# Expert blocks of a routed layer: planned during the attention for three of four chunks, and the side work of both attentions placed anew

## The chip, the cores and the metric

The kernel runs on one core of one Trainium2 chip. The metric is the time of one execution on the device, in microseconds (us). A core has five engines, each of which takes its own instructions in order: TensorE (PE, matmuls; its weight loads are shown as PEld), VectorE (DVE), ScalarE (ACT), GpSimd (POOL) and SyncE (SP, which here only issues DMAs). They wait for each other by semaphores. SBUF is the on-chip memory, PSUM the eight banks into which PE writes.

## The reference, cut to what matters

Two layers work on one sequence of S = 2048 tokens of 128 numbers; each is an attention with 16 heads of 8 and a routed feed-forward part, each behind a layer norm that a vector modulates. In layer 0 the scores get a bias by distance and the feed-forward part sends each token to the two best of 8 experts, beside two shared experts that see every token:

```python
def _L0_ffn_ref(x, rW, rb, W1, b1, W2, b2, sW1, sb1, sW2, sb2):
    xf = x.reshape(-1, D)
    sh = _gelu(jnp.einsum('td,sdh->sth', xf, sW1) + sb1[:, None, :])
    shared = (jnp.einsum('sth,shd->std', sh, sW2) + sb2[:, None, :]).mean(axis=0)
    gates = xf @ rW + rb
    topk_vals, topk_idx = jax.lax.top_k(gates, TOP_K)
    topk_probs = jax.nn.softmax(topk_vals, axis=-1)
    ...
    h = _gelu(jnp.einsum('td,edh->eth', xf, W1) + b1[:, None, :])
    y = jnp.einsum('eth,ehd->etd', h, W2) + b2[:, None, :]
    moe = jnp.einsum('te,etd->td', w, y)
    return (shared + moe).reshape(B, L, D)
# layer 1, attention: k and v come from a latent of 32; scores are clipped and decay with distance
scores = jnp.einsum('bhqd,bhkd->bhqk', qh, kh) * scale
decay = jnp.exp(-LAMBDA_DECAY * TIME_STEP * jnp.abs(idx[:, None] - idx[None, :]))
attn = softmax(clip(scores) * decay)
```

Hidden widths are 512 (layer 0) and 128 (layer 1, eight experts, computed for every token). All is float32.

## The kernel before, in words

The 2048 tokens are 16 tiles of 128 (NT) or 4 chunks of 512 (NC, four tiles each).

**An attention** (`fast(L)` on each engine) is 16 blocks b = (chunk of queries qc, group of four heads g). A block has 16 key tiles by 4 heads = 64 items, an item being a 128x512 piece of scores. Three items make a slot (SL = 3), so a layer has 342 slots. In slot s PE makes the scores of three items in three PSUM banks (banks 0 to 5, two slots deep), ACT takes the exponential of all three in one instruction (L901) into a ring of five slots, and PE multiplies the tiles that were finished three slots ago (LAG = 3) by the values (L1192), into bank 6, where the 16 tiles of a block add up. About three slots of four carry such values. After a block DVE copies bank 6 out (L1758), and until then PE may not begin the next block's values. In layer 0 DVE multiplies the probabilities near the diagonal by tables of the bias (`bands`, L1745) after the exponential; the tables `tb` are loaded for each block by SP (L562), after the bands of the block before. In layer 1 DVE multiplies the scores on the diagonal ahead of the exponential (`diagonals`, L1752), so ACT waits for DVE there; and queries and keys exist in two versions, each made by DVE in three operations (scale L1595, round L1575, rest L1572).

**Side work** rides in the slots: `turn` (transpose a finished block's output and normalise it), `q` and `k` (queries and keys of a later block), and for a finished chunk `aoT`, `out`, `ln`, `lnT` (output projection, residual, layer norm, transposed into hT). The class `Plan` writes by hand into which slot each step goes: the slots f without values. One list serves both layers. PE runs a step behind the slot's values, DVE behind the slot's bands or diagonals, and all steps share PSUM bank 7: each waits until DVE has read the one before. The last chunk's steps come behind the attention.

**Between the attentions** (573 to 849 us) PE computes the gates of all tokens (L1311), DVE picks the two best experts (`top2`) and plans: it counts tokens per expert (`rank`, two small matmuls), gives every token-expert pair a row, expert by expert in blocks of 128 rows, at most NBLK = 39 blocks, and each block its expert. POOL scatters the normed rows to DRAM (`hs`) with 32 indirect DMAs (L802), meanwhile PE and ACT do the shared experts (`hidden0` L1321, `output0` L1332, Gelu L952). Then the blocks run: SP loads rows in groups of four blocks, POOL gathers each block's weights, 514 KB, from the DRAM copy `wcat` into a ring of RW = 5 (L808; it waits until the block five before is done), PE does `turn_rows` (L1356), `hidden_block` (L1366) and `output_block` (L1374), ACT the Gelu (L959), DVE scales (L2050), SP stores to `ys`. Then POOL gathers the result rows (L817, 32 DMAs), DVE adds them (`combine`, L2069) and does layer 1's first layer norm, and PE, ACT and DVE start layer 1 chunk by chunk (`layer1_step`, j = 2 to 7, L1023 to L1090 and L1033). Its last step j = 7 waits on PE until DVE has read the maximum of j = 6, and that stands behind the making of the keys.

SP issues all weight loads in one run at the beginning (L528, layer 0's shared experts, 17 DMAs that make `wcat`, the 2.5 MB of zeros for `hs`, layer 1's projections), and only then enters the loop that loads the bias tables of blocks 1 to 15.

## Time and profile before

| | us |
|---|---|
| median of 3 runs | 1549.95 (1548.42 to 1556.43) |
| profiled execution | 1543.32 |
| its span | 1541.6 |
| attention 0, first to last exponential | 61 to 573 |
| between the attentions | 573 to 849 |
| attention 1, first to last exponential | 849 to 1374 |
| behind it (layer 1's feed-forward part) | 1374 to 1541.6 |

Of the span, PE was busy 1314.0 us (85%), ACT 1069.9 (69%), DVE 604.9 (39%), POOL 137.9 (9%). A busy share is a mean over stages with different limits. In an attention ACT has the highest load of exponentials and the time is its busy time plus its gaps, so one reads the gaps and what ended them. Between the attentions every stage has another limit; there one follows the chain of waits.

### The profile page before, as it was taken

How to read it: one execution, taken by the hardware profiler on the slowest of the kernel's cores; microseconds unless marked ns; L12 is line 12 of the kernel's file. 1: busy time of each engine (PE TensorE's matmuls, PEld its weight loads, DVE VectorE, ACT ScalarE, POOL GpSimd, SP SyncE). 2: the span in 40 equal slices, each digit the busy share in tenths (PEclk: the TensorE clock that was granted, in tenths of full speed). 3: DMA queues.
4: the chain of work that ended last, by engine and by line, in shares of the span. 5: the costliest groups of instructions: out<-in, count | busy, mean ns of one | idle time of the engine just before them, and what ended most of it. 6: DMA issues, size and time to landing. Idle time of an engine off the chain costs nothing.

```text
span 1541.6 us, 20825 instructions
## 1 busy us (share of the span) xinstructions
PE 1314.0 (85%) x8332; PEld 473.9 (31%) x8336; DVE 604.9 (39%) x1477; ACT 1069.9 (69%) x976; POOL 137.9 (9%) x156
## 2 busy tenths in 40 slices
PE   5759998999998987979665889989998889979996
PEld 4212222222222225779522222222222222223222
DVE  6435534335334334012475566252232224223336
ACT  2558998999998982335211877989988889963131
POOL 2221000000000000744440000000000000000000
PEclk8789999999999997989766888999998999987578
DMA  2981211111211110179411000000000000000000
GB/s 69 154 134 41 78 46 42 42 42 42 83 42 42 42 41 2 50 258 309 130 31 31 1 1 1 1 1 1 1 1 1 1 1 1 1 0 1 0 1 27
DMA packets 63361, 69.17 MB, mean 45 GB/s; under 512 B 12560, under 2 KB 55659, under 8 KB 63260
## 3 DMA queue, kind: packets, MB, share of 16 engines
q1 hardware_dynamic: 55596, 43.05, 11.1%
q0 software_dynamic: 7664, 24.73, 4.8%
q8 instruction: 68, 1.11, 0.3%
q14 instruction: 33, 0.27, 0.1%
HBM read 59.41 MB, written 12.57 MB: 47 GB/s over the span
## 4 chain that ended last, share of the span: by engine, by line
PE 52%; DVE 14%; issue 13%; ACT 13%; SPq 4%; POOL 2%; DMA 1%; DVEq 0%; ACTq 0%; POOLq 0%
PE ps L1192 18%; ACT sb_pr L901 12%; PE ps L1175 10%; SPq L528 4%; PE ps L1451 3%; PE ps L1366 3%; PE ps L1374 2%; POOL hs L802 2%; DVE sb_pr L1745 2%; PE ps L1114 2%; DVE sb_yb L1595 2%; PE ps L1472 1%; DVE sb_hib L1575 1%; DVE sb_ot L1758 1%; DVE ps L1752 1%
## 5 line engine op out<-in xcount | busy, mean ns | idle before, releaser
L901 ACT ACTIVATE sb_pr<-ps 128x1536 f32<-128x1536 f32 (+1 forms) x684 | 935.8, 1490 | 119.2 <-DVE ps L1752 60.5
L1192 PE MATMUL ps<-sb_pr,sb_vh 128*9 128x512 f32 x3072 | 424.5, 626 | 29.6 <-DVE sb_ot L1758 28.7
L1175 PE MATMUL ps<-sb_qst,sb_kst 32*128 32x512 f32 (+3 forms) x1664 | 280.8, 487 | 32.7 <-ACT sb_pr L901 28.0
L1175 PEld LDWEIGHTS ps<-sb_qst,sb_kst 32*128 32x128 f32 x1664 | 113.8, 191 | 402.2 <-ACT sb_pr L901 360.7
L1745 DVE TENSOR_TENSOR sb_pr<-sb_pr,sb_tb 128x1024 f32<-128x1024 f32 (+7 forms) x108 | 111.5, 1063 | 95.8 <-ACT sb_pr L901 76.8
L1192 PE MATMUL ps<-sb_pr,sb_vlo 128*9 128x512 f32 x1024 | 137.2, 608 | 6.6 <-DVE sb_pr L1745 6.4
L1175 PE MATMUL ps<-sb_qst,sb_kB 32*128 32x512 f32 (+3 forms) x576 | 104.1, 497 | 29.5 <-ACT sb_pr L901 29.0
L1758 DVE COPY sb_ot<-ps 128x512 f32<-128x512 f32 x32 | 22.1, 690 | 215.7 <-PE ps L1192 215.7
L1175 PEld LDWEIGHTS ps<-sb_qst,sb_kB 32*128 32x128 f32 x576 | 42.4, 200 | 188.4 <-ACT sb_pr L901 157.2
L1752 DVE TENSOR_TENSOR ps<-ps,sb_dtri 128x384 f32<-128x384 f32 (+2 forms) x128 | 51.1, 429 | 94.4 <-PE ps L1175 93.7
L1192 PEld LDWEIGHTS ps<-sb_pr,sb_vh 128*9 128x9 f32 x3072 | 46.6, 89 | 126.8 <-issue 97.6
L959 ACT ACTIVATE sb_hb<-ps,sb_wring 128x128 f32<-128x128 f32 x156 | 44.5, 368 | 54.6 <-PE ps L1366 54.6
L802 POOL DMA_INDIRECT hs<-sb_xall,sb_slots x32 | 31.0, 968 | 466.7 <-DVE sb_slots L2026 457.3
L1595 DVE SCALAR_TENSOR_TENSOR sb_yb<-ps,sb_dup 128x512 f32<-128x512 f32 x64 | 44.2, 691 | 68.1 <-PE ps L1114 52.0
L997 ACT ACTIVATE sb_rbuf<-ps 128x512 f32<-128x512 f32 x32 | 19.1, 597 | 60.7 <-PE ps L1451 49.3
L1451 PE MATMUL ps<-sb_contT,sb_w 65*128 65x512 f32 x64 | 51.4, 919 | 0.0
L846 ACT ACTIVATE sb_hT<-ps,sb_mod 128x512 f32<-128x512 f32 x8 | 6.2, 774 | 60.3 <-PE ps L1023 50.0
L1366 PE MATMUL ps<-sb_hTb,sb_wring 128*128 128x128 f32 x312 | 44.0, 286 | 4.1 <-issue 2.0
L2125 DVE TENSOR_TENSOR sb_hbuf<-sb_rbuf,ps 128x512 f32<-128x512 f32 x32 | 21.8, 686 | 57.9 <-PE ps L1459 46.5
L1575 DVE CAST sb_hib<-sb_yb 128x512 fp32r<-128x512 f32 x91 | 41.5, 456 | 3.1
L1374 PE MATMUL ps<-sb_wring,sb_hb 128*128 128x128 f32 x312 | 42.1, 279 | 0.4 <-ACT sb_hb L959 0.4
L1366 PEld LDWEIGHTS ps<-sb_hTb,sb_wring 128*128 128x128 f32 x312 | 39.6, 199 | 6.3 <-issue 3.6
(301 smaller groups left out, 1115.4 us busy)
## 6 DMA issues: line engine op xcount, KB each, us to landing
sb_tb<-relrows SPq DMA_DIRECT2D x32, 768.0 KB, 5.2
hs<-sb_zrow SPq DMA_DIRECT2D x1, 2496.0 KB, 17.4
ys<-sb_ysb SPq DMA_DIRECT2D x39, 64.0 KB, 4.1
sb_hsb<-hs SPq DMA_DIRECT2D x9, 256.0 KB, 6.1
wcat<-in_L_ffn_W_dram SPq DMA_DIRECT2D x1, 2048.0 KB, 11.3
wcat<-in_L_ffn_W_dram SPq DMA_DIRECT2D x8, 256.0 KB, 13.6
sb_x<-in_L_attn_x_dram SPq DMA_DIRECT2D x4, 256.0 KB, 4.7
sb_w<-in_L_ffn_sW_dram SPq DMA_DIRECT2D x4, 256.0 KB
```

Of the source, the lines that this page charges most:

```text
L528: sp.dma_start(dst, src).then_inc(done, 16)
L802: g.indirect_dma_start(hs, bass.IndirectOffsetOnAxis(ap=slots[:, a, k:k + 1], axis=0), xall[:, k, :], None).then_inc(scattered, 16)
L901: a_.activation(probs(L, lo, hi), ps[:, b:b + hi - lo, :], ACT.Exp).then_inc(exp_done[L], 1)
L1175: last = mm(ps[:, n % (SL * SLOTS), lo:hi], keys(v, g)[part, P * kb:P * (kb + 1)], qst[part, b % 2, v, lo:hi], start=True, stop=True)
L1192: last = mm(ps[32 * h:32 * h + VM, 6, :], v_[:, kb, GH * g + h, 0:VM], probs(L, GH * t + h, GH * t + h + 1)[:, 0, :], start=(kb == 0), sto ...
L1366: mm(ps[:, b % 3, P * k:P * (k + 1)], wring[:, b % RW, P * k:P * (k + 1)], hTb[:, q % 2, P * i:P * (i + 1)], start=True, stop=True).then_i ...
L1374: last = mm(ps[:, 3 + b % 2, 0:P], hb[:, b % HB, P * k:P * (k + 1)], wring[:, b % RW, HID0 + D * k:HID0 + D * (k + 1)], start=(k == 0), st ...
L1451: mm(bank(n % 2), w11[:, HID1 * e:HID1 * (e + 1)], contT[:, CW * c:CW * (c + 1)], start=True, stop=True).then_inc(hh_psum, 1)
L1575: link(v.tensor_copy(hib[:], yb[:]))
L1595: return v.scalar_tensor_tensor(yb[:], src, float(np.exp(far if sign else -far)), dup[:, sign, :], ALU.mult, ALU.mult)
L1745: v.tensor_tensor(p_, p_, e_[:, :, P * a:P * (a + n)], ALU.mult).then_inc(fixed[0], 1)
L1752: v.tensor_tensor(s_, s_, dtri[:].unsqueeze(1).to_broadcast([P, hi - lo, P]), ALU.mult)\
```

## The change

Parts, as the code has them:

- **Two plans.** `Plan(L)` makes a list for each layer by a rule: for each block the steps in their order are put into as many slots of the block's window as there are steps, those with the lowest `busy` first: 1 for a slot with values, 2 more for one with bands (layer 0) or with diagonals in it or in the next (layer 1).
- **Two banks in turn.** Values of block b go to bank 6 + b % 2, the side steps meanwhile use the other. Before the values of block b PE waits until DVE has read all side steps of the window before (`PLAN[L].before`), instead of for the copy of the block just finished. Two banks are zeroed at the start of an attention, and PE waits for that ahead of its first scores.
- **Halved steps in layer 1.** `q` and `k` are split into `q`/`q2` and `k`/`k2`, one version each.
- **Gates and plan inside attention 0.** For chunks 0 to 2: `gate`, `top`, `mask` as side steps, then `rank` and four pieces of `plan` in block 13. POOL then scatters 24 DMAs and gathers the first five weights while the attention still runs.
- **The last chunk beside the blocks.** Expert blocks come in two parts: up to 31 of chunks 0 to 2, up to 15 of chunk 3, 46 in all (12 groups of rows for 10). The 14 steps of the last chunk (`aoT` ... `plan`) stand behind blocks 0 to 13; its 8 scatters stand on POOL beside the weights of blocks 20 to 23; the first 16 gathers of results beside the weights of blocks 38 to 45.
- **Shared experts behind the blocks,** in turns with the start of layer 1, and the bias terms (`bias_terms`) as a fifth product within `output0`.
- **Late weight loads.** SP loads the shared experts' weights behind the tables of block 1, layer 1's behind block 2's, `wcat` expert by expert behind those of blocks 3 to 10, the zeros behind block 11's.

```diff
+    def busy(self, s):
+        cost = 1 if s >= LAG and TILES_AT[s - LAG] else 0
+        if self.L == 0:
+            cost += 2 if s and any(banded(t) for t in TILES_AT[s - 1]) else 0
+        else:
+            cost += 2 if diagonal_runs(s) or s + 1 < NSLOT and diagonal_runs(s + 1) else 0
+        return cost
+    def place(self, b, steps):
+        lo, hi = self.window[b]
+        slots = sorted(sorted(range(lo, hi), key=lambda s: (self.busy(s), s))[:len(steps)])
...
 (SP)
                 for b in range(1, NB):
                     sp.wait_ge(fixed[0], fixes_until(NT * b))
                     bias_tables(b % NG)
+                    if b == 1:
+                        load_shared()
+                    elif b == 2:
+                        load_layer1()
+                    elif b < 3 + E0:
+                        scratch_rows(b - 3)
+                    elif b == 3 + E0:
+                        scratch_zeros()
...
 (POOL)
+            pool.wait_ge(slots_ready, 1)
+            for k in range(*TILES[0]):
+                for a in range(2):
+                    spread_rows(k, a)
+            for b in range(NBLK):
+                weights_of(b)
+                if LATE_SPREAD <= b < LATE_SPREAD + TC:
...
+                if FIRST_COLLECT <= b < FIRST_COLLECT + 2 * TC:
...
 (PE, values)
-                    if kb == 0:
-                        pe.wait_ge(acc_copied[L], b + 1)
+                    if kb == 0 and b:
+                        n, m = PLAN[L].before[b]
+                        pe.wait_ge(aux_read[L], n)
...
 (PE, behind the blocks)
             for c in range(NC):
-                for j in range(2, 8):
-                    layer1_step(j, c)
+                if c + 1 < NC:
+                    hidden0(SH0 * (c + 1))
+                output0(c)
+                if c:
+                    layer1_start(c - 1)
+                if c + 1 < NC:
+                    hidden0(SH0 * (c + 1) + 1)
+            layer1_start(NC - 1)
```

**DVE in block 9 of attention 1.** `dtri` are the diagonals, `yb`, `hib`, `qst` one version of the next queries, `ot` the copy of a finished block, `onorm` and `aoc` its `turn`. Before:

```order
919 L1758 COPY sb_ot<-ps 128x512
920 L1657 RECIPROCAL sb_onorm<-ps 128x16
921 L1660 TENSOR_TENSOR sb_aoc<-ps,sb_onorm 128x4x32
922 L1752 TENSOR_TENSOR ps<-ps,sb_dtri 128x128
923 L1752 TENSOR_TENSOR ps<-ps,sb_dtri 128x3x128
924 L1595 SCALAR_TENSOR_TENSOR sb_yb<-ps,sb_dup 128x512
925 L1575 CAST sb_hib<-sb_yb 128x512
926 L1572 SCALAR_TENSOR_TENSOR sb_qst<-sb_hib,sb_sgn,sb_yb 128x512
927 L1595 SCALAR_TENSOR_TENSOR sb_yb<-ps,sb_dup 128x512
928 L1575 CAST sb_hib<-sb_yb 128x512
929 L1572 SCALAR_TENSOR_TENSOR sb_qst<-sb_hib,sb_sgn,sb_yb 128x512
930 L1752 TENSOR_TENSOR ps<-ps,sb_dtri 128x3x128
```

and after:

```order
1030 L1804 TENSOR_TENSOR sb_aoc<-ps,sb_onorm 128x4x32
1031 L1732 SCALAR_TENSOR_TENSOR sb_yb<-ps,sb_dup 128x512
1032 L1712 CAST sb_hib<-sb_yb 128x512
1033 L1709 SCALAR_TENSOR_TENSOR sb_qst<-sb_hib,sb_sgn,sb_yb 128x512
1034 L2003 TENSOR_TENSOR ps<-ps,sb_dtri 128x128
1035 L2003 TENSOR_TENSOR ps<-ps,sb_dtri 128x3x128 x2
1036 L2003 TENSOR_TENSOR ps<-ps,sb_dtri 128x128
1037 L2003 TENSOR_TENSOR ps<-ps,sb_dtri 128x2x128 x2
1038 L2003 TENSOR_TENSOR ps<-ps,sb_dtri 128x128
1039 L2003 TENSOR_TENSOR ps<-ps,sb_dtri 128x3x128
1040 L1732 SCALAR_TENSOR_TENSOR sb_yb<-ps,sb_dup 128x512
```

The six operations on the queries stood between two diagonals; now three stand ahead of all diagonals of the block and three behind.

**POOL from the scatter to the second attention.** Rows to `hs` are the scatter, `wring` the weights of a block, rows from `ys` the gather of results. Before:

```order
71 L793 UNCONDITIONAL_BRANCH
72 L802 DMA hs<-sb_xall,sb_slots 4992x128 x32
73 L808 DMA sb_wring<-wcat,sb_wix 128x1028 x39
74 L817 DMA sb_yg<-ys,sb_slots 128x128 x32
75 L828 TENSOR_LOAD sb_flag
```

and after:

```order
72 L882 DMA hs<-sb_xall,sb_slots 5888x128 x24
73 L888 DMA sb_wring<-wcat,sb_wix 128x1028 x21
74 L882 DMA hs<-sb_xall,sb_slots 5888x128 x2
75 L888 DMA sb_wring<-wcat,sb_wix 128x1028
76 L882 DMA hs<-sb_xall,sb_slots 5888x128 x2
77 L888 DMA sb_wring<-wcat,sb_wix 128x1028
78 L882 DMA hs<-sb_xall,sb_slots 5888x128 x2
79 L888 DMA sb_wring<-wcat,sb_wix 128x1028
80 L882 DMA hs<-sb_xall,sb_slots 5888x128 x2
81 L888 DMA sb_wring<-wcat,sb_wix 128x1028 x15
82 L896 DMA sb_xall<-ys,sb_slots 128x128 x2
83 L888 DMA sb_wring<-wcat,sb_wix 128x1028
```

Pairs of scatters now stand between the weights of blocks 20 to 24, and pairs of gathers between those of blocks 38 to 45 (seven pairs ahead of a weight); 18 gathers are left at the end.

**PE behind the last block.** `wgt` is the transpose of the routing weights, `sb_hT,sb_w` a shared expert's first product, `sb_w,sb_hbuf` its second, and from `sb_xn` to the second `sb_sq,sb_headones` the start of layer 1 for a chunk. Before, the shared experts stood ahead of the blocks, and behind them came:

```order
801 L1374 MATMUL ps<-sb_wring,sb_hb 128x128 x8
802 L1265 MATMUL ps<-sb_ident,sb_wgt 10x128 x16
803 L1347 MATMUL ps<-sb_b,sb_wT 128x128 x16
804 L1023 MATMUL ps<-sb_ident,sb_xn 128x128 x4
805 L1068 MATMUL ps<-sb_hT,sb_wq 128x512
```

and after (the end of chunk 1's shared experts and the start of layer 1 for chunk 0):

```order
827 L1504 MATMUL ps<-sb_w,sb_hbuf0c 128x128 x4
828 L1504 MATMUL ps<-sb_w,sb_hbuf 128x128 x4
829 L1136 MATMUL ps<-sb_ident,sb_xn 128x128 x4
830 L1181 MATMUL ps<-sb_hT,sb_wq 128x512
831 L1182 MATMUL ps<-sb_hT,sb_wk 128x512
832 L1183 MATMUL ps<-sb_hT,sb_wv 128x512
833 L1187 MATMUL ps<-sb_kv,sb_wdn 32x512
834 L1190 MATMUL ps<-sb_lat,sb_wup 128x512
835 L1192 MATMUL ps<-sb_wup,sb_lat 128x128 x4
836 L1198 MATMUL ps<-sb_lat,sb_wupst 128x512
```

On PE's one queue the shared experts and the starts of layer 1 now stand one behind the other, a whole start at a time.

## Rows read from the trace of the kernel before

**Rows 1.** Windows by stage: length, busy time (count) of five engines, clock, DMA.
```profile
core 0: us, PE busy (x) PEld busy (x) DVE busy (x) ACT busy (x) POOL busy (x), PEclk, DMA share, GB/s
61.00:573.00 512.00, 455.27 (x3214) 115.73 (x3212) 200.76 (x314) 468.38 (x342) 22.16 (x16) 0.96 0.22 56
...
664.00:749.00 85.00, 80.47 (x663) 77.98 (x663) 19.05 (x48) 45.56 (x157) 31.98 (x35) 0.95 0.87 289
749.00:849.00 100.00, 57.27 (x162) 27.34 (x163) 62.56 (x194) 13.05 (x23) 30.39 (x32) 0.64 0.14 34
849.00:1374.00 525.00, 472.78 (x3410) 129.07 (x3414) 188.67 (x415) 467.33 (x342) 0.00 (x0) 0.92 0.00 1
```

**Rows 2.** Window of block 1 in attention 0, exponentials (L901) alone.
```profile
92.80:144.10 51.30, 29.90 (x23) 0.80 0.37 107
```

**Rows 3.** Timeline, attention 0: start, length, engine, instruction, idle before and its releaser.
```profile
104.29 20.44 SPq L562 DMA_DIRECT2D sb_tb<-relrows  x4
110.64 1.23 DVE L1745 TENSOR_TENSOR sb_pr<-sb_pr,sb_tb 128x1024 f32<-128x1024 f32 x1 [17.66 <-DMA sb_tb<-relrows]
...
118.98 1.45 ACT L901 ACTIVATE sb_pr<-ps 128x1536 f32<-128x1536 f32 x1 [19.05 <-PE ps L1175]
```

**Rows 4.** Waits of 848 to 1374 us: us in total, times, longest.
```profile
ACT sb_pr L901 <- DVE ps L1752: 60.5, 37, 11.2
```

**Rows 5.** Timeline, block 9 of attention 1.
```profile
1165.42 0.69 DVE L1595 SCALAR_TENSOR_TENSOR sb_yb<-ps,sb_dup 128x512 f32<-128x512 f32 x1 [0.48 <-PE ps L1114]
...
1167.39 0.69 DVE L1595 SCALAR_TENSOR_TENSOR sb_yb<-ps,sb_dup 128x512 f32<-128x512 f32 x1
...
1169.96 2.79 ACT L901 ACTIVATE sb_pr<-ps 128x1536 f32<-128x1536 f32 x2 [3.54 <-DVE ps L1752]
```

**Rows 6.** Timeline, end of attention 0, and chain of waits, first rows for the blocks.
```profile
575.69 0.69 DVE L1758 COPY sb_ot<-ps 128x512 f32<-128x512 f32 x1 [1.17 <-PE ps L1192]
...
659.10 4.77 DMA sb_hsb<-hs
```

**Rows 7.** Timeline of the blocks: first and last Gelu, block 5's weights and product.
```profile
668.18 1.14 ACT L959 ACTIVATE sb_hb<-ps,sb_wring 128x128 f32<-128x128 f32 x4 [19.36 <-PE ps L1366]
...
672.61 0.94 POOL L808 DMA_INDIRECT sb_wring<-wcat,sb_wix  x1 [8.52 <-PE ps L1374]
...
677.97 1.06 PE L1366 MATMUL ps<-sb_hTb,sb_wring 128*128 128x128 f32 x8
...
746.76 1.14 ACT L959 ACTIVATE sb_hb<-ps,sb_wring 128x128 f32<-128x128 f32 x4 [0.65 <-PE ps L1366]
```

**Rows 8.** Groups of POOL, 573 to 849 us: busy, mean ns, idle before.
```profile
L808 POOL DMA_INDIRECT sb_wring<-wcat,sb_wix x39 | 36.6, 939 | 46.6 <-PE ps L1374 45.0 <-issue 1.5
L802 POOL DMA_INDIRECT hs<-sb_xall,sb_slots x32 | 31.0, 968 | 466.7 <-DVE sb_slots L2026 457.3 <-issue 9.4
```

**Rows 9.** Groups of PE, 573 to 664 us: the shared experts.
```profile
L1321 PE MATMUL ps<-sb_hT,sb_w 128*128 128x512 f32 x64 | 30.1, 626 | 0.0
L1332 PE MATMUL ps<-sb_w,sb_hbuf 128*128 128x128 f32 x256 | 29.3, 275 | 0.8 <-ACT sb_hbuf L952 0.8
```

**Rows 10.** Timeline, table load behind the last Gelu.
```profile
747.92 1.28 ACT L962 ACT_TABLE_LOAD   x1
749.21 0.23 ACT L962 ACTIVATE sb_gsm<-sb_gsm 128x16 f32<-128x16 f32 x1
```

**Rows 11.** Timeline, starts of layer 1 by chunk and the first exponential.
```profile
770.48 1.09 PE L1023 MATMUL ps<-sb_ident,sb_xn 128*128 128x128 f32 x4 [9.09 <-issue]
...
809.80 1.06 PE L1023 MATMUL ps<-sb_ident,sb_xn 128*128 128x128 f32 x4
...
827.00 1.06 PE L1023 MATMUL ps<-sb_ident,sb_xn 128*128 128x128 f32 x4
...
843.75 0.59 PE L1033 MATMUL ps<-sb_sq,sb_headones 128*128 128x512 bf16 x1 [4.50 <-DVE sb_nmx L1568]
...
848.90 2.79 ACT L901 ACTIVATE sb_pr<-ps 128x1536 f32<-128x1536 f32 x2 [11.20 <-DVE ps L1752]
```

**Rows 12.** Timeline of DVE, gathered rows added beside POOL's gathers and after them.
```profile
763.18 2.32 DVE L2069 SCALAR_TENSOR_TENSOR sb_x<-sb_yg,sb_gsm,sb_x 128x128 f32<-128x128 f32 x8 [1.06 <-DMA sb_yg<-ys,sb_slots]
...
794.24 2.30 DVE L2069 SCALAR_TENSOR_TENSOR sb_x<-sb_yg,sb_gsm,sb_x 128x128 f32<-128x128 f32 x8
```

732 lines of the change are left out of this document (435 added, 297 removed).

## The prediction, on record before the changed kernel ran

> **What bounds the kernel now.** I read the table of windows first, with one stage in each line. In the two attentions ACT is busy 468.4 of 512.0 us and 467.3 of 525.0 us [rows 1]. Its 342 exponentials a layer don't change, so an attention is their time plus ACT's gaps: 43.6 us in layer 0 and 57.7 in layer 1. Then I asked what ended the gaps. In layer 0 one of them is 19.05 us long, in block 1: the bias tables went out on SP at 104.29, behind all weight loads, DVE's bands waited 17.66 us for them and ACT waited behind DVE [rows 3]. In layer 1 ACT waits 60.5 us for DVE's diagonals, 37 times [rows 4]; the longest, 11.2, is the one before the first exponential [rows 11], so 49.3 lie inside the attention. The timeline shows one: DVE makes two versions of the queries from 1165.42 on, the second begins at 1167.39, so a version is 1.97 us, and ACT stands 3.54 us until the diagonal queued behind them is done [rows 5].
>
> Between the attentions, from 573 to 848.9, no engine bounds all. The blocks run at PE's pace, 80.5 of 85 us busy at a DMA share of 0.87 [rows 1]. The chain before them is scatter and row load, which the shared experts cover. Behind them it is PE, DVE and each other's results, at a mean clock of 0.64 [rows 1]. The profiled execution took 1543.3 us, 1.7 more than its span; the median is 1549.95, so 6.6 us are added at the end.
>
> **Attention 0: −26.6.** With one block's tables issued right behind the bands of the block before, the 19.05 us go. That leaves 24.6 of gaps. Side steps no longer stand in slots with bands, and the copy of a block is not waited for; I estimate that half of the 24.6, about 12, ends. New ones come: in blocks 0 to 2 the rule has more steps than cheap slots, so steps stand in consecutive slots, and the first stands in slot 0; the one bank of side steps makes PE wait for DVE there. I put about 5 on them. 17 remain, 43.6 − 17 = 26.6. Bounds: 6 remain (only the start), or all 24.6 do. The gates and the plan are three steps a chunk and five more in block 13, in slots without values; a step is a few operations under 1 us on a DVE that is busy 201 of 512 us [rows 1], so I price them at nothing, and if that cover were gone at some 5.
>
> **Attention 1: −39.6.** The 49.3 of waits for diagonals go, 57.7 − 49.3 = 8.4 stay. But blocks 0 to 2 have some ten halved steps each, in consecutive slots of about 1.37 us (468.4 / 342), and each takes DVE 1.97 [rows 5]: 10 × 0.6 = 6 a block, less what two slots of scores ahead absorb (2.7), some 3 us × 3 = 10. 18 remain. Bounds: 8 and 35 (each halved step of three blocks bare, and as much for those that lie next to a diagonal). The two banks zeroed at the start, with PE waiting for them, cost +1 (a copy of one bank is 0.69 [rows 6]; 0 to 2).
>
> **The middle: −5.** On the old time line the last copy of a block's values is at 575.69 [rows 6]. Now the scatter of chunks 0 to 2 begins some 51 slots before that, 70 us; its 24 DMAs at a pitch of (31.0 + 9.4) / 32 = 1.26 [rows 8] need 30. So only the copy, its turn and constants stand ahead of the row load, 4 us, and from the row load to the first Gelu 659.10 to 668.18 = 9.1 us [rows 6, 7], with a table load of 1.3 [rows 10]: first Gelu of the blocks at 590.1 instead of 668.18. The shared experts, 30.1 + 29.3 us [rows 9], don't vanish, they return below.
> Blocks: 39 took 746.76 − 668.18 = 78.6, 2.07 a block [rows 7]; 46 take 95.2. The 14 late steps put about 4 us of PE work and some waits between them: +5 (0 to 15). POOL is the new term. Block 5's weights were issued at 672.61 and multiplied at 677.97, 5.4 us later [rows 7]: they land just in time, so what delays their issue delays the block. With two scatters or two gathers ahead of them an issue takes 0.94 + 0.3 + 2 × 1.26 = 3.76 us instead of 2.07, +1.7. With each pair POOL loses 1.7 against PE, 4 times for the scatters (6.8) and 7 for the gathers (11.9). 590.1 + 95.2 + 5 + 6.8 + 11.9 = 709.0 for the last Gelu, where it was 746.76.
> Behind it: two changes of ACT's table, 1.28 each [rows 10], 2.6; the first shared units, bare, 5.5 (two of 30.1 / 8 = 3.76, the first partly beside the last block); 16 turned routing weights at 0.275 [rows 9] and a wait, 4.9: 722.0. The other six hidden units are 6 × 3.76 = 22.6, the four outputs 4 × (29.3 / 4 + 0.9 for the bias product) = 32.9. The starts of layer 1: 17.2 us between those of two chunks (809.80, 827.00 [rows 11]), at a clock of 0.64 and PE busy 57% of the time [rows 1]. At full clock a start is between 17.2 × (1 − 0.57 × 0.36) = 13.7 and 17.2; since wide products of the shared experts now stand between the starts, the clock should stay up, and I take 15.1: four are 60.3. That gives 837.8. From the last product of the choice to the first exponential 848.90 − 843.75 = 5.1 [rows 11], and a table load, 1.3: 844.2, against 848.9.
> Late weight loads only move: what SP issues behind the tables of block 1 or later must land ahead of the next block's, hundreds of KB in blocks of 28 us. Nothing, unless the fifth rival holds.
> Layer 1's last stage is not touched: 0.
>
> Sum: 1543.3 − 26.6 − 39.6 + 1 − 5 = 1473.1, and with 6.6 **1480 us** as a median. A measurement of this kernel can tell 0.5%, about 8 us, from no change.
>
> **A rule of the skill on the tables.** The table load took 1.28 us, and ACT's next instruction began at once [rows 10]. The Trainium skill, "ScalarE: Activation LUTs" ("What ACT_TABLE_LOAD costs"), adds a drain of 1.38 us and counts 2.66 for each change of set. By its rule the changes would cost 2.7 more, 1483; the row decides for 1480.
>
> **Rivals.**
> 1. The middle lengthens. If PE waits for DVE within a start (whole starts stand on its queue, j = 7 waits for the maximum) and its clock falls to half again, four starts take 19.7 (half of 809.80 − 770.48) + 3 × 17.2 = 71.3 for 60.3, +11, and late steps each stop the blocks, +10: **1501**. For it speaks the clock of 0.64; against it the shared experts between the starts.
> 2. Packed side steps move the stalls. Diagonal waits go, but waits of PE for the one side bank take their place, and half of 26.6 + 39.6 is kept: +33, **1513**. For it: the 1.97 us of a version above the slot's 1.37; against it: only three blocks a layer are that full.
> 3. POOL's bursts are absorbed by the ring of five weights, −18.7, or the attentions lose nearly all gaps: **1458** with part of either. For it: block 5's issue waited 8.52 for PE [rows 7], and POOL waits 45.0 us in all for PE [rows 8], so there is slack of a kind; against: DMA share 0.87, the weights can't run ahead.
> 4. It doesn't do what it says: the plan of chunks 0 to 2 ends too late, and scatter and row load stand bare behind the attention, 24 × 1.26 = +30: **1510**.
> 5. Slower than before. The place is SP's queue in attention 0: loads of 500 KB and more stand behind each block's tables. If they delay the next tables as the weights of the start did in block 1, each such block pays up to 19.05 [rows 3]. It decides from four blocks on: 4 × 19 = 76 eats the 70 gained, and with five to eight of ten blocks the time is **above 1560**. For it: that block of rows 3, 51.30 us with ACT busy 29.90 [rows 2]. Against it: there the loads were some MB at once at a DMA share of 0.37 [rows 2], while the blocks' stage moved 289 GB/s [rows 1], by which 0.5 MB are 2 us of a block of 28.
> 6. DVE slowed by POOL. The addition of gathered rows has two inputs in SBUF and took 2.32 us beside POOL's gathers and 2.30 after them [rows 12]: no contention to be seen. If POOL's descriptor writing held DVE wherever they now meet (24 scatters in the attention, 16 gathers), up to 12 us: **1492**. The Trainium skill, "GPSIMD Engine Reference" ("Key points"), says that GpSimd shares its SBUF interfaces with VectorE and contends with instructions of two SBUF inputs; by that rule this rival would hold, the row speaks against it.
>
> **How the numbers follow.** Forecast 0.60, rival 1 0.15, rival 2 0.12, rival 3 0.07, rival 4 0.02, rival 5 0.02, rival 6 0.02. The likeliest's own range: attentions −8 to +10, middle −10 to +10, together 1465 to 1495. The range reaches to rival 3 below and to rival 1 and most of 2 above, 1455 to 1512; rival 5 and parts of 2 and 3 are out. Faster by over 0.5%: all but rival 5 and the mixtures next to it, 0.96; within 0.5% 0.02; slower 0.02.
>
> **What the changed profile would show.** ACT's gaps fall to about 17 and 18; none ends on DVE behind the load of `tb` in block 1, and none on a diagonal over 1 us in blocks 8 to 11 of layer 1; those left are in blocks 0 to 2 and end on PE. The scatter of 24 ends before the last exponential. The first Gelu of the blocks comes 14 us behind the last copy, blocks follow at 2.07, but at about 3.8 next to the scatters and gathers. Starts of layer 1 take 15 us at a clock near 1. The first exponential of layer 1 is 32 us earlier, at 817. I am wrong if gaps above 30 us stay in an attention (then rival 2), if a start takes over 17 us (rival 1), or if tables of blocks 2 to 12 are waited for (rival 5).

## The result, and the profile after

The changed kernel took 1485.11 us (median of 4 runs, 1481.79 to 1487.12), the kernel before 1549.18 beside it: a ratio of 0.958, 95% interval 0.954 to 0.963. In a later batch, on another chip it seems, the same two took 1488.45 (6 runs) and 1537.86: 0.968 (0.964 to 0.972). The two intervals don't meet, and it is the kernel before that moved between them (11 us), so the gain is about 3 to 4.5%. The forecast was 1480, 1455 to 1512.

The profiled execution took 1486.0 us, its span 1484.3. The stages of the changed kernel, in the view of windows (columns as in [rows 1]):

```profile
core 0: us, PE busy (x) PEld busy (x) DVE busy (x) ACT busy (x) POOL busy (x), PEclk, DMA share, GB/s
62.20:548.90 486.70, 456.83 (x3243) 118.27 (x3243) 213.86 (x403) 466.65 (x342) 54.41 (x45) 0.98 0.24 76
548.90:823.20 274.30, 211.28 (x1310) 159.69 (x1313) 101.84 (x337) 92.17 (x241) 76.78 (x81) 0.91 0.38 116
823.20:1322.90 499.70, 454.49 (x3410) 124.22 (x3410) 190.12 (x415) 467.68 (x342) 0.00 (x0) 0.97 0.00 1
1322.90:1484.30 161.40, 134.08 (x364) 45.34 (x356) 74.31 (x256) 36.39 (x56) 0.00 (x0) 0.75 0.02 7
```

| us | before | forecast | after | off by |
|---|---|---|---|---|
| start to first exponential | 61.0 | +1 | 62.2 (+1.2) | 0 |
| attention 0 | 512.0 | −26.6 | 486.7 (−25.3) | +1.3 |
| between | 275.9 | −5 | 274.3 (−1.6) | +3.4 |
| attention 1 | 525.0 | −39.6 | 499.6 (−25.4) | +14.2 |
| last stage | 167.7 | 0 | 161.4 (−6.3) | −6.3 |
| span | 1541.6 | −70.2 | 1484.3 (−57.3) | +12.9 |

So the profiled execution lies 12.9 above its forecast of 1473.1. The median is only 5 above 1480, because the 6.6 us between the profiled execution of before and its median, which I carried over, do not exist for the changed kernel (1486.0 against a median of 1485.1). Two errors half cancelled, and a reader should take the 12.9 as the error of the sum.

**Attention 0.** The timeline of the changed kernel, SP and DVE, that answers to [rows 3]:

```profile
77.97 0.92 SPq L611 DMA_DIRECT2D sb_tb<-relrows  x2
78.93 2.21 SPq L577 DMA_DIRECT2D sb_w<-in_L_ffn_sW_dram  x4
...
100.44 1.23 DVE L1996 TENSOR_TENSOR sb_pr<-sb_pr,sb_tb 128x1024 f32<-128x1024 f32 x1 [2.77 <-ACT sb_pr L1007]
```

The tables go out before the loads, and DVE's band waits 2.77 us for ACT, not 17.66 for a DMA. ACT's gaps are 486.7 − 466.7 = 20.0 (forecast 17).

**Attention 1.** Waits of the changed kernel from 823 to 1323 us (total, times, longest), for [rows 4], and its windows of blocks 0 to 2 and 3 to 15:

```profile
ACT sb_pr L1007 <- PE ps L1313: 25.5, 28, 1.4
ACT sb_pr L1007 <- DVE ps L2003: 4.2, 8, 1.5
...
823.20:931.30 108.10, 92.95 (x618) 24.80 (x618) 67.55 (x119) 87.98 (x63) 0.00 (x0) 0.91 0.00 1
931.30:1322.90 391.60, 361.54 (x2792) 99.42 (x2792) 122.57 (x296) 379.70 (x280) 0.00 (x0) 0.99 0.00 1
```

The diagonals' waits are gone, 60.5 us to 4.2. In their place ACT waits for PE, 25.5 us, and 20.1 of the 32.0 us of gaps lie in blocks 0 to 2 (108.1 − 88.0). The prediction had named gaps above 30 us in an attention as its sign of being wrong toward rival 2, and this is one.

**Between.** The last copy of a block is at 551.56 and the first Gelu of the blocks at 566.87, 15.3 later (forecast 14.4). GpSimd had sent its last early scatter at 511.12. Timeline of the changed kernel, GpSimd and ACT near the end of the blocks:

```profile
666.32 0.94 POOL L896 DMA_INDIRECT sb_xall<-ys,sb_slots  x1 [0.30 <-issue]
666.88 1.14 ACT L1058 ACTIVATE sb_hb<-ps,sb_wring 128x128 f32<-128x128 f32 x4 [2.62 <-PE ps L1472]
667.57 0.94 POOL L896 DMA_INDIRECT sb_xall<-ys,sb_slots  x1 [0.30 <-issue]
668.82 0.94 POOL L888 DMA_INDIRECT sb_wring<-wcat,sb_wix  x1 [0.30 <-issue]
670.07 0.94 POOL L896 DMA_INDIRECT sb_xall<-ys,sb_slots  x1 [0.31 <-issue]
670.55 1.14 ACT L1058 ACTIVATE sb_hb<-ps,sb_wring 128x128 f32<-128x128 f32 x4 [2.52 <-PE ps L1472]
...
677.95 1.14 ACT L1058 ACTIVATE sb_hb<-ps,sb_wring 128x128 f32<-128x128 f32 x4 [2.45 <-PE ps L1472]
```

GpSimd never waits here (issue 0.30 only), and blocks follow at 3.67 us: its pace is the blocks' pace. From 566.87 to 677.95 are 111.1 us; the forecast had 118.9. Then PE, the starts of layer 1 in the changed kernel, with the last step of each (L1146) and the first exponential:

```profile
720.89 0.60 PE L1136 MATMUL ps<-sb_ident,sb_xn 128*128 128x128 f32 x4
...
753.14 0.60 PE L1136 MATMUL ps<-sb_ident,sb_xn 128*128 128x128 f32 x4
...
768.60 0.58 PE L1146 MATMUL ps<-sb_sq,sb_headones 128*128 128x512 bf16 x1 [4.82 <-DVE sb_nmx L1705]
...
799.99 0.59 PE L1146 MATMUL ps<-sb_sq,sb_headones 128*128 128x512 bf16 x1 [4.82 <-DVE sb_nmx L1705]
800.36 1.06 PE L1136 MATMUL ps<-sb_ident,sb_xn 128*128 128x128 f32 x4
...
823.22 2.79 ACT L1007 ACTIVATE sb_pr<-ps 128x1536 f32<-128x1536 f32 x2 [1.47 <-DVE ps L2003]
```

PE stands 4.82 us in two of the starts, and 4.50 in the last, until DVE has read the maximum. The granted clock in the four starts was 0.83, 0.76, 0.75 and 0.70, not the "near 1" of the prediction. From the last Gelu to the first exponential are 145.3 us, where the forecast had 844.2 − 709.0 = 135.2.

### The profile page after: what moved, and what is told of

It is laid out like the page before. It is cut to its first block, busy times and chain, and to the rows that moved or that the text cites. A ratio compares the mean times of both kernels' runs of the same rounds, so it can differ in the third digit from the quotient of the medians.

```text
span 1484.3 us, 21235 instructions
## 1 busy us (share of the span) xinstructions
PE 1293.2 (87%) x8454; PEld 471.9 (32%) x8459; DVE 615.0 (41%) x1533; ACT 1078.9 (73%) x1006; POOL 148.8 (10%) x163
## 4 chain that ended last, share of the span: by engine, by line
PE 58%; ACT 15%; issue 13%; DVE 13%; DMA 1%; SPq 0%; DVEq 0%; POOL 0%; ACTq 0%; POOLq 0%
PE ps L1333 19%; ACT sb_pr L1007 13%; PE ps L1313 11%; PE ps L1472 3%; PE ps L1480 3%; PE ps L1588 2%; PE ps L1504 2%; PE ps L1227 2%; PE ps L1490 2%; DVE sb_pr L1996 2%; DVE sb_yb L1732 2%; PE ps L1609 1%; DVE ps L2003 1%; PE ps L1235 1%; DVE sb_hib L1712 1%
## 5 line engine op out<-in xcount | busy, mean ns | idle before, releaser
L1333 PE MATMUL ps<-sb_pr,sb_vh 128*9 128x512 f32 x3072 | 409.7, 606 | 1.5 <-DVE sb_pr L1996 1.3
L1313 PE MATMUL ps<-sb_qst,sb_kst 32*128 32x512 f32 (+3 forms) x1664 | 275.6, 480 | 37.3 <-ACT sb_pr L1007 27.5
L1313 PEld LDWEIGHTS ps<-sb_qst,sb_kst 32*128 32x128 f32 x1664 | 109.6, 185 | 390.8 <-ACT sb_pr L1007 348.2
L1996 DVE TENSOR_TENSOR sb_pr<-sb_pr,sb_tb 128x1024 f32<-128x1024 f32 (+7 forms) x108 | 111.1, 1063 | 78.9 <-ACT sb_pr L1007 77.6
L1313 PE MATMUL ps<-sb_qst,sb_kB 32*128 32x512 f32 (+3 forms) x576 | 103.9, 470 | 22.9 <-ACT sb_pr L1007 22.4
L1058 ACT ACTIVATE sb_hb<-ps,sb_wring 128x128 f32<-128x128 f32 x184 | 52.5, 369 | 59.7 <-PE ps L1472 59.7
L882 POOL DMA_INDIRECT hs<-sb_xall,sb_slots x32 | 34.3, 1071 | 344.0 <-DVE sb_slots L1982 334.6
L1472 PE MATMUL ps<-sb_hTb,sb_wring 128*128 128x128 f32 x368 | 51.5, 284 | 18.3 <-issue 15.5
L1110 ACT ACTIVATE sb_rbuf<-ps 128x512 f32<-128x512 f32 x32 | 19.1, 597 | 57.1 <-PE ps L1588 43.8
L888 POOL DMA_INDIRECT sb_wring<-wcat,sb_wix x46 | 45.0, 978 | 88.7 <-PE ps L1480 82.3
L1472 PEld LDWEIGHTS ps<-sb_hTb,sb_wring 128*128 128x128 f32 x368 | 46.0, 196 | 21.7 <-issue 19.0
L1480 PE MATMUL ps<-sb_wring,sb_hb 128*128 128x128 f32 x368 | 48.7, 275 | 0.5 <-ACT sb_hb L1058 0.5
L2252 DVE TENSOR_TENSOR sb_ysb<-ps,sb_rows 128x128 f32<-128x128 f32 x46 | 13.4, 291 | 79.7 <-PE ps L1480 77.0
L1588 PE MATMUL ps<-sb_contT,sb_w 65*128 65x512 f32 x64 | 45.8, 824 | 0.0
```

The lines of the kernel that those rows point to most:

```text
L882: g.indirect_dma_start(hs, bass.IndirectOffsetOnAxis(ap=slots[:, a, k:k + 1], axis=0), xall[:, k, :], None)\
L888: g.indirect_dma_start(wring[:, b % RW, :], None, wcat, bass.IndirectOffsetOnAxis(ap=wix[:, b:b + 1], axis=0))\
L1058: a_.activation(hb[:, b % HB, P * k:P * (k + 1)], ps[:, b % 3, P * k:P * (k + 1)], ACT.Gelu, bias=wring[:, b % RW, 2 * HID0 + k:2 * HID0 + ...
L1313: last = mm(ps[:, n % (SL * SLOTS), lo:hi], keys(v, g)[part, P * kb:P * (kb + 1)], qst[part, b % 2, v, lo:hi], start=True, stop=True)
L1333: last = mm(ps[32 * h:32 * h + VM, 6 + b % 2, :], v_[:, kb, GH * g + h, 0:VM], probs(L, GH * t + h, GH * t + h + 1)[:, 0, :], start=(kb == ...
L1472: mm(ps[:, b % 3, P * k:P * (k + 1)], wring[:, b % RW, P * k:P * (k + 1)], hTb[:, q % 2, P * i:P * (i + 1)], start=True, stop=True).then_i ...
```

## The experiments

One table for all, read from each trace: "blocks" from the first to the last Gelu instruction, "to L1" from there to the first exponential of layer 1, then attention 1, in it the sum over 1.354 us a slot (the interval of undisturbed exponentials) in blocks 0 to 2, 5 and 8, and the last stage. A wait ahead of a block's first exponential is counted to that block, even if steps of the block before caused it.

| kernel | blocks | to L1 | att. 1 | b0–2 | b5 | b8 | last | span |
|---|---|---|---|---|---|---|---|---|
| before | 79.3 (39) | 101.4 | 525.0 | 19.1 | 7.4 | 5.4 | 167.7 | 1541.6 |
| changed | 111.8 | 144.5 | 499.6 | 22.8 | 0.1 | 5.7 | 161.4 | 1484.3 |
| changed, again | 114.4 | 144.6 | 499.6 | 22.8 | 0.0 | 5.6 | 161.4 | 1487.8 |
| loads_first | 112.1 | 147.1 | 498.1 | 22.9 | 0.0 | 4.1 | 161.9 | 1519.9 |
| pool_relief | 99.0 | 146.1 | 497.1 | 23.3 | 0.0 | 2.6 | 162.9 | 1472.1 |
| j7_late | 114.2 | 135.4 | 502.4 | 28.6 | 0.1 | 2.6 | 162.9 | 1482.3 |
| read_both | 117.0 | 145.0 | 492.2 | 18.6 | −0.1 | 2.5 | 165.5 | 1488.6 |
| kept_busy | 113.4 | 145.7 | 496.7 | 22.9 | 0.0 | 2.6 | 160.7 | 1483.7 |
| one_slot | 113.4 | 146.2 | 509.6 | 32.6 | 1.1 | 2.6 | 165.3 | 1499.7 |
| starts_together | 113.1 | 148.8 | 498.0 | 22.8 | 0.1 | 4.1 | 161.9 | 1490.8 |
| spaced | 112.9 | 145.0 | 497.9 | 12.9 | 6.8 | 4.1 | 162.0 | 1481.4 |
| all_four | 102.7 | 136.9 | 492.7 | 13.7 | 7.2 | 2.5 | 159.1 | 1456.7 |
| without_j7 | 99.2 | 145.9 | 494.7 | 16.3 | 6.7 | 2.5 | 162.6 | 1472.0 |
| early_norm | 99.3 | 136.9 | 489.7 | 16.2 | 0.0 | 2.5 | 159.9 | 1451.8 |

Where nothing was edited a stage still differs by some us between kernels (the blocks 111.8 to 117.0, b8 2.5 to 5.7), so a single trace tells 5 us in a stage at best. The largest such difference is in blocks 0 to 2: 28.6 in j7_late for 22.8 to 23.3 in the five others that leave attention 1 alone. The granted clock there was 0.86 in j7_late and 0.91 to 0.92 in the others, so part of what such a block loses comes and goes with the clock.

### loads_first: all weight loads ahead of the tables

```diff
+                load_shared()
+                for e in range(E0):
+                    scratch_rows(e)
+                scratch_zeros()
+                load_layer1()
                 for b in range(1, NB):
                     sp.wait_ge(fixed[0], fixes_until(NT * b))
                     bias_tables(b % NG)
-                    if b == 1:
-                        load_shared()
...
```

> The changed kernel (profiled execution: attention 0 from 62.2 to 548.9 us, 486.7 long, gaps of ACT 20.0) with one part undone: SP issues all weight loads before the tables of block 1 again. If the late loads alone removed the stall of block 1, one gap of about 19 us is back there, attention 0 is 505 to 507 long and all the rest as it was: 1502 to 1506. Rival: with the side steps moved off the bands, the block absorbs part of it, or the tables were late for another reason: attention 0 under 495.

Measured: 1521.6 us (one run), attention 0 521.0 long, 34.3 more. The timeline of loads_first, SP, DVE and ACT:

```profile
101.27 4.83 SPq L577 DMA_DIRECT2D hs<-sb_zrow  x1
106.14 15.67 SPq L577 DMA_DIRECT2D sb_wq<-in_L_attn_Wq_dram  x1
...
124.69 17.73 SPq L611 DMA_DIRECT2D sb_tb<-relrows  x4
131.17 2.90 DVE L1992 TENSOR_TENSOR sb_pr<-sb_pr,sb_tb 128x1024 f32<-128x1024 f32 x2 [35.24 <-DMA sb_tb<-relrows]
...
136.67 1.45 ACT L1003 ACTIVATE sb_pr<-ps 128x1536 f32<-128x1536 f32 x1 [34.01 <-PE ps L1309]
```

ACT has one gap of 34.0 us, in block 1, as the theory has it and not as its rival; all the rest of attention 0 is as in the changed kernel. The size was missed since the undoing isn't exact: here the run of loads begins at 59.62, behind the choice of the attention's path, and the tables go out at 124.69; in the kernel before it began some 20 us sooner and they went out at 104.29 [rows 3]. So it is the place of the loads that makes the stall: 19 us in the kernel before, and 34 where the loads start that late.

### pool_relief: GpSimd's bursts taken out of the blocks

```diff
-LATE_SPREAD = 20
+LATE_SPREAD = 19
...
-                if LATE_SPREAD <= b < LATE_SPREAD + TC:
+                if LATE_SPREAD <= b < LATE_SPREAD + 2 * TC:
...
-                if FIRST_COLLECT <= b < FIRST_COLLECT + 2 * TC:
...
-                        collect(c, i)
-            for c in range(2, NC):
+            pool.wait_ge(scattered, 16 * 2 * NT)
+            stored_until(BLOCKS[0][1])
+            for c in range(NC):
```

> The changed kernel with GpSimd's bursts taken out of the blocks: one scatter beside each of eight weight loads (blocks 19 to 26) in place of two beside each of four, and the 16 gathers behind the last weights. If the bursts delay the blocks' weights (blocks 20 to 25 at 3.25 us and 39 to 45 at 3.53 us each, against 2.04 between), the seven last blocks return to about 2.07 (-10) and the scatter costs 3.5 where it cost 6: last Gelu of the blocks about 12 us earlier, 1471 to 1475. The gathers of chunk 0 end some 12 us after the last weights, still ahead of their use. Rival: the blocks were slow there because of their own transfers (DMA share 0.9), then they keep their pace and the gathers come late: 1483 to 1492.

Measured: 1472.96 us, a ratio of 0.957 (0.952 to 0.962), which is 12 and 15 us under the changed kernel's two medians. In the batch in which the kernel before took about as long as here (1537.86, here 1534.52), the changed kernel had 0.968. The blocks take 99.0 us in place of 111.8. The windows of three stretches of the changed kernel, then of pool_relief:

```profile
600.00:625.50 25.50, 18.70 (x155) 17.65 (x156) 5.00 (x13) 10.42 (x37) 17.15 (x18) 1.00 0.82 259
625.50:652.00 26.50, 25.41 (x220) 24.84 (x221) 5.95 (x16) 14.43 (x51) 13.07 (x15) 1.00 0.97 317
652.00:676.70 24.70, 14.51 (x116) 13.30 (x116) 3.01 (x9) 8.44 (x30) 18.23 (x20) 1.00 0.69 205
```

```profile
600.00:625.50 25.50, 22.00 (x185) 20.87 (x184) 5.63 (x15) 12.35 (x44) 18.37 (x19) 1.00 0.92 289
625.50:645.00 19.50, 17.84 (x156) 17.30 (x156) 4.25 (x11) 10.29 (x36) 8.12 (x9) 1.00 0.95 308
645.00:663.00 18.00, 17.38 (x151) 16.88 (x151) 4.12 (x11) 10.29 (x36) 9.49 (x11) 1.00 0.95 315
```

With gathers between the weights the DMA engines were busy 0.69 of the time and PE 14.5 of 24.7 us, and without them 0.95 and 17.4 of 18.0. The transfers are not the limit at the bursts, GpSimd's issuing is. The gathers came in time behind the blocks (to L1: +1.6).

### j7_late: the last step of a start put behind the next product

```diff
                 if c:
-                    layer1_start(c - 1)
+                    for j in range(2, 7):
+                        layer1_step(j, c - 1)
                 if c + 1 < NC:
                     hidden0(SH0 * (c + 1) + 1)
-            layer1_start(NC - 1)
+                    if c:
+                        layer1_step(7, c - 1)
+            for j in range(2, 8):
+                layer1_step(j, NC - 1)
+                if j == 3:
+                    layer1_step(7, NC - 2)
```

> The changed kernel with TensorE's last step of the start of layer 1 (j = 7) put behind the next product of the shared experts (chunks 0 and 1) or behind the first products of the next start (chunk 2). In the changed kernel TensorE stood 2.8, 4.8 and 4.8 us for VectorE's maximum there. If the wait is bare, starts 0 to 2 get shorter by 2.8, 4.8 and 3 to 4.8 us, the first exponential of layer 1 comes 9 to 12 us earlier: 1473 to 1477. Rival: VectorE is what the middle waits for, the wait turns up at the next product that needs it: within 3 us of 1485.

Measured: 1484.4 us, 0.966 (0.960 to 0.972). The timeline of j7_late, PE:

```profile
763.61 0.61 PE L1146 MATMUL ps<-sb_sq,sb_headones 128*128 128x512 bf16 x1
764.00 5.48 PE L1490 MATMUL ps<-sb_hT,sb_w 128*128 128x512 f32 x8
769.32 0.38 PE L1146 MATMUL ps<-sb_sq,sb_headones 128*128 128x512 bf16 x1
```

The product stands in the wait, which is gone, and the stretch fell from 144.5 to 135.4, as expected; in the total it didn't show, since this run's blocks and attention 1 were 2.4 and 2.8 longer, the latter by blocks 0 to 2 at the lower clock of the table. The pair all_four and without_j7 below settles it.

### read_both: both versions read from the bank at once

```diff
                 link(weighted(1, 1, 0, c, src))
+                if read:
+                    weighted(1, 1, 1, c, src, yb2).then_inc(read[0], 1)
...
-                weighted(1, 1, 1, c, src).then_inc(read[0], 1)
+                if y is yb:
+                    weighted(1, 1, 1, c, src).then_inc(read[0], 1)
                 dve.wait_ge(*read)
-                split(keys(1, g)[:, cols], 1).then_inc(k_ready[1], 1)
+                split(keys(1, g)[:, cols], 1, y).then_inc(k_ready[1], 1)
```

> The changed kernel; in attention 1 VectorE reads the product of a query or key unit for both versions in the first half step (the second into a buffer of its own) and only the splitting of the second version stays in the second half step. VectorE's work is the same, the bank is free 1.2 us sooner. If blocks 0 to 2 lose their 24.3 us over 1.354 a slot because a key's cycle (product 1.2, first version 1.97, read of the second 0.69) is longer than its two slots (2.74), the gaps of those blocks fall to under 12 us: 1471 to 1477. Rival: TensorE has too much work there (93 of 108 us busy, its clock partly at the lower level), then the blocks keep 18 us or more of it: 1481 to 1487.

Measured: 1483.7 us, 0.964 (0.960 to 0.969). Waits in blocks 0 to 2, of the changed kernel, then of read_both:

```profile
ACT sb_pr L1007 <- PE ps L1313: 15.9, 16, 1.4
PEld ps L1237 <- DVE sb_yb L1732: 15.6, 9, 2.5
PE ps L1237 <- DVE sb_yb L1732: 8.5, 8, 1.6
```

```profile
ACT sb_pr L1008 <- PE ps L1314: 14.3, 17, 1.5
PEld ps L1238 <- DVE sb_yb L1733: 11.3, 8, 2.4
PE ps L1238 <- DVE sb_yb L1733: 4.4, 4, 1.5
```

PE's waits for the bank fall from 15.6 to 11.3 as its weight loads show them; the waits of its matmuls, 8.5 and 4.4, lie inside the same stretches and don't add. ACT's waits for PE fall only from 15.9 to 14.3, and the three blocks' loss from 22.8 to 18.6, at a clock of 0.90 for 0.91. The bank's cycle is a part of it, not the whole: it falls between both expectations, nearer to the rival.

### one_slot, spaced: how the steps are placed in attention 1

one_slot puts the two halves of a step in one slot again:

```diff
...
+        whole = [step for step in steps if step[0] not in ("q2", "k2")]
-        slots = sorted(sorted(range(lo, hi), key=lambda s: (self.busy(s), s))[:len(steps)])
+        slots = sorted(sorted(range(lo, hi), key=lambda s: (self.busy(s), s))[:len(whole)])
...
+            if self.L == 1 and step[0] in ("q", "k"):
+                self.at[s].append((step[0] + "2",) + step[1:])
```

> The changed kernel with the halving undone: q with q2 and k with k2 stand in one slot each, in the cheapest slots by the same rule, so VectorE makes both versions in one piece (3.9 us). If halving is what removed the diagonals' waits, they come back in part where a q stands just ahead of them: attention 1 over 505 (499.6 before). If it was the placing off the diagonals alone, attention 1 is 495 to 502, and blocks 0 to 2, with half as many slots taken, lose less than their 22.8.

Measured: attention 1 509.6, blocks 0 to 2 32.6 (one run, 1501.4 us). Without halving attention 1 is 10 us longer, nearly all in the three full blocks: the opposite of what the second reading expected. ACT's waits in one_slot are 23.1 us for PE and 11.3 for the diagonals. The clock in blocks 0 to 2 was 0.81 there for 0.91, so how much of the 10 is the lower clock, and how much the longer pieces on DVE, isn't separated.

spaced lets a slot right behind another cost 1:

```diff
+    def spread(self, lo, hi, n):
+        best = {s: (self.busy(s), [s]) for s in range(lo, hi)}
+        for _ in range(n - 1):
+            best = {s: min((c + self.busy(s) + (a == s - 1), p + [s]) for a, (c, p) in best.items() if a < s)
+                    for s in range(lo, hi) if any(a < s for a in best)}
+        return min(best.values())[1]
...
-        slots = sorted(sorted(range(lo, hi), key=lambda s: (self.busy(s), s))[:len(steps)])
+        slots = self.spread(lo, hi, len(steps))
```

> The changed kernel with another rule of placing in both layers: a step in the slot right behind another costs 1, so steps spread over the window, some of them into slots with diagonals or bands (2). If the stalls of blocks 0 to 2 and 8 of attention 1 and of blocks 4, 8 and 12 of attention 0 come from steps in consecutive slots that wait for the one bank, the sums over 1.354 a slot fall by a third or more (24.2 and 37.4 now). Rival: a step costs its own time wherever it stands, and those beside diagonals cost more: both sums equal or larger.

Measured: blocks 0 to 2 12.9 in place of 22.8, but block 5 6.8 (from 0.1) and block 9 4.9 (from 1.2); attention 1 in all 497.9, attention 0's sum 23.1 for 24.2. Neither expectation holds for a whole layer. For the three full blocks the first does: the steps' density is what they lose by. PE's waits for the bank there, which were 15.6 us as its weight loads show them in the changed kernel, are in spaced:

```profile
PEld ps L1244 <- DVE sb_yb L1739: 5.2, 6, 0.9
```

ACT waits there 4.1 us for PE (it was 15.9) and 7.4 for the diagonals, next to which some steps now stand.

### starts_together: the shared experts all ahead of the starts

```diff
 (ACT)
-                if n in (4, 6):
-                    for j in range(2, 6):
-                        layer1_step(j, n // 2 - 2)
-            for c in range(NC - 2, NC):
+            for c in range(NC):
...
 (PE)
-                if c:
-                    layer1_start(c - 1)
                 if c + 1 < NC:
                     hidden0(SH0 * (c + 1) + 1)
-            layer1_start(NC - 1)
+            for c in range(NC):
+                layer1_start(c)
```

> The changed kernel with all shared experts ahead of the four starts of layer 1, as they stood before, only behind the blocks. If the shared experts between the starts keep TensorE's clock up and cover VectorE, the starts run at the lower clock again, 17 to 20 us each in place of 15.1, 16.0, 16.3 and 17.3: the stretch from the blocks' last Gelu to the first exponential of layer 1 grows from 144.5 to 152 to 160. Rival: each start is bound by its own chain, the order doesn't matter: 143 to 148.

Measured: 148.8, between both expectations; the starts of chunks 1 to 3 begin at 773.40, 790.80 and 808.02, 17.2 to 17.4 apart as before, with PE waiting 4.5 us for the maximum in each. Taking turns is worth 2 to 4 us by this one run (the stretch is 144.5 to 147.1 in the kernels that leave it alone), not the 11 of my first rival.

### kept_busy: products that nobody reads where TensorE stood idle

```diff
+            def fill(n, b):
+                for _ in range(n):
+                    mm(bank(b), ident[:], dup[:, 0, :], start=True, stop=True)
...
             for n in range(E1):
                 hidden1(n)
+            fill(2, 2)
             turn_weights(1, PARTS * E1, wpart)
```

> The changed kernel; TensorE makes products that nobody reads (identity by a 128x512 table, some 0.9 us each) where it stood idle: 4 before the last maximum of the start of layer 1, 3 around the choice ahead of attention 1, 6 ahead of the last norm's transposes of layer 1, 5 around the turning of its routing weights. If TensorE's clock falls because it stood idle there, the low stretches after 812.7 (20.5 us), 877.6 (6.8), 1328.1 (13.7) and 1369.1 (51.2) go or shrink, and the last stage (161.4) and attention 1 (499.6) get up to 25 and 5 us shorter: 1455 to 1475. Rival: the clock falls for another reason (long wide products), then the products only delay: 1484 to 1495 with the same low stretches.

Measured: 1489.3 us (2 runs), last stage 160.7. Its windows in the last stage, behind those of the changed kernel:

```profile
1328.00:1369.00 41.00, 32.07 (x100) 14.62 (x100) 19.39 (x102) 13.04 (x19) 0.00 (x0) 0.83 0.01 1
1369.00:1420.30 51.30, 48.84 (x72) 11.21 (x72) 15.31 (x23) 9.72 (x15) 0.00 (x0) 0.50 0.00 0
```

```profile
1358.50:1372.20 13.70, 13.70 (x20) 5.02 (x18) 6.93 (x65) 4.01 (x7) 0.00 (x0) 0.50 0.00 1
1372.20:1382.40 10.20, 8.53 (x29) 3.10 (x27) 9.48 (x14) 1.19 (x2) 0.00 (x0) 1.00 0.00 0
1382.40:1419.90 37.50, 37.50 (x53) 7.94 (x53) 6.19 (x9) 7.84 (x12) 0.00 (x0) 0.50 0.00 0
```

The low stretch didn't go: it came earlier and in two pieces, 13.7 + 37.5 us, both with PE busy throughout. So the idle time ahead of it isn't what it takes; the rival holds for this stretch. For the short one at the beginning of the stage the first expectation holds: the first 35.5 us of the stage had a clock of 0.95 for 0.81 (13.7 us at 0.50 became 3.4). Over the whole stage the time at 0.50 fell from 83 to 69 us, and the added products took the gain back. Around the choice ahead of attention 1 the low time fell from 20.5 to 13.6 us, and attention 1 was 496.7 for 499.6, within what it varies by. Filling gains nothing that shows in the total.

### after_again, all_four, without_j7, early_norm: do the terms add?

all_four joins the edits of pool_relief, j7_late and read_both with the spacing of spaced in blocks 0, 1, 2 and 4 of attention 1; without_j7 leaves one out; early_norm takes block 4 out of the spacing:

```diff
-        if self.L == 1 and b in (0, 1, 2, 4):
+        if self.L == 1 and b in (0, 1, 2):
             slots = self.spread(lo, hi, len(steps))
```

> The changed kernel itself, beside two further kernels on one chip: 0.955 to 0.967 of the kernel before.

> The changed kernel with four edits: GpSimd's bursts taken out of the blocks (12.8 us in the trace of pool_relief), the last step of a start of layer 1 put later (9.1 us between blocks and attention 1 in j7_late), both versions read at once, and steps spaced out in blocks 0 to 2 and 4 of attention 1 (9.9 and 1.8 us in spaced). If the terms add, blocks' first to last Gelu about 99, from there to the first exponential 135 to 138, attention 1 about 487: a span near 1450, 32 to 37 us below the changed kernel of this call. Rival: they take from the same slack (a faster middle meets the clock's low stretches again, and the two edits of attention 1 cure the same wait): 15 to 25 us below.

> The same without the later last step of the starts. If the 9.1 us of j7_late are real in the total, this is 7 to 11 us slower than all_four. Rival: they are given back, since a start that ends sooner leaves TensorE idle at another place at the lower clock: within 4 us of all_four.

> all_four without the spacing in block 4 of attention 1, where the spaced steps end with the transposes of the norm in the window's last slot (108) and block 5 lost 7.2 us over 1.354 a slot (one interval of 6.0). If block 5's values wait for that last step, block 5 returns to about 0 and block 4 to 2.6: attention 1 of 492.7 becomes 487 to 488, in total 5 us less than all_four (a ratio 0.003 lower, less than the interval of a few runs). Rival: block 5 loses its time otherwise (the clock was at its lower level for 6.8 us there), then attention 1 stays over 491.

Measured in one batch: the changed kernel 1488.45 (0.968, just above what I had noted), all_four 1460.08 (0.949, 0.945 to 0.952), without_j7 1471.02 (0.955, 0.951 to 0.960). So the later last step is worth 10.9 us in the total, and all four 28.4, between both expectations. What lacks is 3.7 in the blocks (102.7 for 99) and 5.7 in attention 1 (492.7 for 487), where block 5 lost 7.2. The expectation of early_norm puts that down to the norm's transposes in the window's last slot (108). The trace shows another step: the interval of 6.0 lies ahead of slot 106, the first of block 5, and PE waits there for block 5's queries. Spacing had moved `q` from slot 102 to 105 and `q2` from 103 to 107. The timeline of all_four, PE and DVE:

```profile
966.19 0.75 DVE L1722 SCALAR_TENSOR_TENSOR sb_qst<-sb_hib,sb_sgn,sb_yb 128x512 fp32r<-128x512 f32 x1
967.00 0.65 PE L1320 MATMUL ps<-sb_qst,sb_kst 32*128 32x512 f32 x1 [3.45 <-DVE sb_qst L1722]
```

So it is block 5's scores that waited, not its values. In blocks 0 to 2 both edits together lose 13.7, 16.3 and 16.2, where spacing alone lost 12.9: reading both versions adds nothing to spacing that shows, as the rival had it (the two cure the same wait).

early_norm, which puts block 4's steps back, `q` among them, then took 1449.54 us (0.944, 0.942 to 0.947, 5 runs) beside 1538.25 for the kernel before: 2.4% below the changed kernel by the ratios. Block 5 returned to 0.0 and block 4 to 2.6, as expected; attention 1 is 489.7, 2 more than expected (block 0 lost 8.5 for 6.4). Its windows by stage:

```profile
61.40:548.10 486.70, 456.95 (x3243) 118.24 (x3243) 213.73 (x403) 466.55 (x342) 54.40 (x45) 0.98 0.24 76
548.10:802.20 254.10, 212.28 (x1309) 159.68 (x1310) 101.85 (x336) 91.90 (x242) 76.76 (x81) 0.91 0.40 125
802.20:1291.90 489.70, 451.35 (x3411) 124.27 (x3413) 187.11 (x415) 467.25 (x342) 0.00 (x0) 0.98 0.00 1
1291.90:1451.80 159.90, 132.60 (x364) 44.89 (x356) 74.32 (x256) 36.27 (x56) 0.00 (x0) 0.76 0.02 7
```

It is faster than both kernels: 20 us less between the attentions and 10 less in attention 1 than the changed kernel, with the same work on every engine.

## Why the prediction was right or wrong

- **Attention 0, right** (−25.3 for −26.6). The stall of block 1 was the tables' place in SP's queue (loads_first brings it back). The gates I had at nothing: blocks 4, 8 and 12, which hold them, lose 4.8, 2.8 and 3.6 us over their slots, where they lost 1.8, 0.4 and −0.2 before. How much of these 9 us is the gates' and how much the consecutive slots' no run separates. Block 13 with the plan loses 1.3, for 7.4 before.
- **Attention 1, the step that failed** (−25.4 for −39.6). The term "10 × 0.6 = 6 a block, less what two slots of scores ahead absorb (2.7), some 3 us × 3 = 10" was mis-sized: the three blocks lose 22.8, 7.6 each. The kernel before lost 19.1 in them, and the 6.8 counted to block 3 besides, since that is one wait of ACT for a diagonal queued behind the keys that block 2 makes. So blocks 0 to 3 went only from 25.9 to 22.9; the change gained in blocks 5, 9, 10 and 11, that lost 7.4, 7.4, 5.5 and 5.1 and now 0.0 to 1.6. I took DVE's time of a version for the whole price. Shown: density is most of it (spaced, 9.9 back), and the bank's cycle is part of it (read_both, 4.2 back, which is no further gain where the steps are spaced). How much density costs through the bank (its waits fell from 15.6 to 5.2 in spaced) and how much through PE's own load (93 of 108 us busy, a mean clock of 0.91) is open; no run separates them. Nor does a run separate what the two banks in turn gave from what the placement gave. I also priced block 8, whose six steps stand in consecutive slots, at nothing: 2.5 to 5.7.
- **Bank memset, not shown:** +1.2 for +1, but the first exponential comes anywhere from 60.3 to 63.5 us in kernels that all zero two banks.
- **Blocks, right in mechanism, 8 us too dear.** The bursts: five blocks at the scatters take 16.3 us and seven at the gathers 24.7, that is 5.9 and 10.2 more than at 2.07 each, for 6.8 and 11.9; pool_relief confirms them. The first 20 blocks, with the late steps, take 43.6 us, 2.2 more than at 2.07, for 5. And 46 blocks have 45 intervals, 2.1 us less.
- **Behind the blocks, 10 us too cheap.** The outputs took 9.5 us each, not 8.2 (the bias products 0.4 for each of four tiles, and 0.15 us a tile in the pace): +5. The starts took 15.1, 16.0, 16.3 and 17.3, not 15.1: +4.4. I had named the wait for the maximum as the condition of rival 1 and priced it only with a lower clock. It stands bare, 4.8 us in starts 1 and 2, and as bare in start 3 (4.50), where PE's products ahead of it ran at full pace (1.09 us); moving the step gives 9 to 11 us back. The clock didn't stay up either, as I had argued from the wide products between the starts: 0.70 to 0.83. The last start is over the 17 us that I had named as the sign of rival 1.
- **Last stage, missed.** I had it at 0 and it fell by 6.3. Its instructions are the same: PE's clock was at 0.50 for 65 us before and for 51.3 now, and the clock's mean over the stage was 0.71 and 0.75. The long low stretch is 51 us in most kernels here and 65 in others with the same stage (read_both, 165.5 us; one_slot, 165.3; without_j7, 162.6), so most of this gain isn't the change's doing, and that it brings the sum 6 us nearer to the forecast is luck; what decides between the two lengths is open.
- **The rivals.** Rival 1 holds for its wait, not for the price. Rival 2 holds for a quarter: 15.5 of 66.2 us of the attentions' gain is missing. Rival 3 fell: the ring of weights doesn't absorb a burst. Rival 4 fell: the last early scatter went out 38 us before the attention's end. Rival 5 fell: no table of blocks 2 to 12 was waited for. Rival 6 fell in its price. In the changed kernel DVE's additions of gathered rows no longer meet a gather (GpSimd waits for them), but its bands meet the scatters, and they take 1.22 and 1.76 us beside them and without them. The contention shows on the other engine: a scatter's issue, 0.96 us otherwise, took 1.41, 1.58, 1.63 and 2.32 us beside the bands, and two weight gathers took 1.60 and 1.61 us for 0.94. It cost nothing here, 38 us ahead of the attention's end. The timeline of the changed kernel:

```profile
490.44 2.90 DVE L1996 TENSOR_TENSOR sb_pr<-sb_pr,sb_tb 128x1536 f32<-128x1536 f32 x2 [0.86 <-ACT sb_pr L1007]
490.71 2.32 POOL L882 DMA_INDIRECT hs<-sb_xall,sb_slots  x1 [0.30 <-issue]
```

- **The table load.** Between the blocks and the shared experts two loads stand one behind the other, 679.11 to 680.40 and 680.65 to 681.95, each with its function right behind. This chip's rows show 1.3 us for a change, and the 2.66 of the Trainium skill ("ScalarE: Activation LUTs", "What ACT_TABLE_LOAD costs") would be too much here.

## What to carry to other kernels

A step of side work that rides in slots costs little while the slots around it are empty; where ten stand in fourteen slots, price the block as a whole and not the step, and space them, but keep early those whose result the next block needs first: spacing that made the next block's queries late cost 7 us in one wait. When transfers are issued by an engine just in time, every other issue put between them is paid by the consumer at its full price; put them behind the last of the critical ones. A wait seen on an engine that works in order (here 4.8 us for a maximum) is worth one move of the instruction behind the next independent piece.

## What the hardware showed that I had not expected

TensorE's granted clock was at 0.50 for 37.5 to 65 us at a stretch in the last stage of every kernel. In the changed one the engine was busy for 48.8 of the 51.3 us, and without a gap in the last 46.3. Products put into the idle time ahead only shifted it (13.7 + 37.5), while they did shorten a low stretch that lay over idle time (13.7 to 3.4). Weight gathers at GpSimd's pace of 1.25 us an issue held the DMA engines at 0.69, where the same transfers alone reach 0.95 and 315 GB/s. That issue is itself slowed where VectorE multiplies two operands from SBUF: 2.32 us in place of 0.96 beside two bands of 1536 columns, while the bands take what they always take. And the kernel before had medians of 1549.18, 1534.52, 1541.68, 1537.86 and 1538.25 us in five batches, while the changed one differed by 3 between two.
